# New step orders on all five engines of a two-layer, software-pipelined attention and expert kernel

### What is the reference?

```python
x = x + attn_a(layernorm(x))      # x: (32, 256, 128)
x = x + ffn(layernorm(x))
x = x + attn_b(layernorm(x), W)
x = x + ffn(layernorm(x))

def attn_a(x):                    # 16 heads of 8
    xc = xh - mean(xh, axis=1)    # over the tokens
    corr = softmax(einsum('bthd,bThd->bhtT', xc, xc))
    return einsum('bhtT,bThd->bthd', corr, xh)

def attn_b(x, W):                 # banded, one head
    s = where(abs(i - j) > 64, -1e9, x @ W @ x.T)
    return x + relu(softmax(s) @ x)

def ffn(x):
    z = rmsnorm(x, norm1_w)
    q, lat = rope(z @ Wq.T), layernorm(z @ Wdkv.T, ln_g, ln_b)
    k, v = rope(lat @ Wuk.T), lat @ Wuv.T
    x = x + softmax(causal(q @ k.T / sqrt(8))) @ v @ Wo.T
    z = rmsnorm(x, norm2_w)
    e = argmax(z @ gate_w.T + gate_b)
    return x + relu(z @ W1[e].T + b1[e]) @ W2[e].T + b2[e]   # 4 experts, 512 hidden
```

### What does the change do?

The four order lists are replaced. Each engine does the same steps for the same sequences in the same round, but in another order within the round; on TensorE this also gives other neighbours on the PSUM rings. The alias cmax for cq on VectorE is gone. The waits in the steps, the buffers, the LAG table and the arithmetic are as before.

```diff
--- before.py
+++ after.py
@@ -56,27 +56,23 @@
 BAND_ONLY = set("f_xz bzt bt bs bmax bexp bpt bra".split())
 
 ORDER_A = {
-    "pe": "cpv1 f0 cq0 cot1 f1 cq1 zt u0 f2 cq2 lat at u1 f3 cq3 q y u2 d0 f4 cq4 xc lt u3 fpv0 f5 cq5 k u4 d1 f6 xt fot0 "
-          "mt f7 v bzt hs u5 u6 d2 lg fpv1 ck0 ck1 bt u7 fot1 ck2 d3 ck3 cpv0 ck4 ck5 cot0",
-    "dve": "p_mom wtc1 cmax0 p_norm cmax1 cdiv1 f_mom cmax2 l_mom f_norm cmax3 l_norm y1 rq d0 cmax4 xc_cp wtf0 cmax5 rk d1 xm "
-           "fdiv0 d2 wtf1 route d3 fdiv1 wtc0 cdiv0",
-    "act": "f0 f1 zt u0 f2 at u1 f3 u2 f4 lt sqx u3 f5 u4 f6 xt mc v bzt sh f7 u5 u6 ck0 ck1 bt u7 ck2 ck3 ck4 ck5",
-    "pool": "p_rstd f_rstd l_rstd f_nat f_xz y_rms rqa acc rka csel0 csel1 csel2 xmid f_val csel3 csel4 csel5",
-    "sp": "xload qd fx kd md fs keep",
+    "pe": "f0 cpv1 cq0 f1 u0 cot1 f2 cq1 zt u1 cq2 at f3 u2 cq3 lat y d0 f4 q cq4 cq5 lt u3 k fpv0 xc xt u4 mt f5 d1 "
+          "f6 bzt fot0 u5 v f7 ck0 u6 ck1 fpv1 lg u7 ck2 d2 ck3 cpv0 hs fot1 ck4 ck5 bt cot0 d3",
+    "dve": "p_mom wtc1 cq0 p_norm cdiv1 f_mom cq1 cq2 l_mom cq3 y1 l_norm rq xm f_norm d0 cq4 cq5 rk wtf0 xc_cp d1 "
+          "fdiv0 wtf1 d2 route wtc0 fdiv1 cdiv0 d3",
+    "act": "f0 f1 f2 u0 zt at f3 u1 u2 f4 lt u3 u4 mc sqx f5 xt bzt f6 u5 v f7 ck0 ck1 u6 u7 ck2 ck3 sh ck4 ck5 bt",
+    "pool": "p_rstd f_rstd f_nat l_rstd y_rms rqa f_xz rka csel0 csel1 acc csel2 csel3 xmid csel4 f_val csel5",
+    "sp": "qd xload md kd fx fs keep",
 }
 ORDER_B = {
-    "pe": "cpv1 cq0 bs cot1 cq1 zt u0 cq2 lat at u1 cq3 bpt q y u2 d0 cq4 lt bra u3 cq5 k u4 d1 xt mt v u5 bzt u6 d2 lg bt "
-          "ck0 ck1 u7 ck2 d3 ck3 cpv0 ck4 ck5 cot0",
-    "dve": "p_mom wtc1 cmax0 p_norm bmax cdiv1 cmax1 f_mom cmax2 l_mom f_norm cmax3 l_norm y1 rq d0 cmax4 bra cmax5 rk d1 xm d2 "
-           "route d3 wtc0 cdiv0",
-    "act": "bexp zt u0 at u1 bpt u2 lt u3 u4 xt mc v bzt u5 u6 bt ck0 ck1 u7 ck2 ck3 ck4 ck5",
-    "pool": "p_rstd f_rstd l_rstd f_xz y_rms rqa acc rka xmid csel0 csel1 csel2 csel3 csel4 csel5",
-    "sp": "xload qd kd md keep",
+    "pe": "bs u0 cq0 cpv1 cq1 cot1 cq2 zt at u1 lat cq3 d0 q cq4 bpt u2 y cq5 lt u3 u4 k bra mt d1 u5 xt u6 ck0 u7 "
+          "lg bzt ck1 d2 ck2 d3 bt ck3 ck4 cpv0 ck5 v cot0",
+    "dve": "bmax p_mom cq0 wtc1 p_norm cdiv1 cq1 cq2 f_mom l_mom cq3 l_norm d0 rq f_norm cq4 y1 cq5 xm rk bra d1 d2 "
+          "route d3 wtc0 cdiv0",
+    "act": "bexp u0 zt u1 at bpt u2 lt u3 u4 mc u5 xt u6 ck0 ck1 u7 bzt ck2 bt ck3 ck4 ck5 v",
+    "pool": "p_rstd l_rstd f_rstd rqa f_xz y_rms acc csel0 xmid csel1 csel2 csel3 rka csel4 csel5",
+    "sp": "xload qd md kd keep",
 }
-for _order in (ORDER_A, ORDER_B):
-    _order["dve"] = _order["dve"].replace("cmax", "cq")
-
-
 def steps(engine, r):
 
     order = ORDER_A if r - LAG["first"] < B else ORDER_B
```

### What did one profiled run look like?

How to read it: one execution, slowest core, us unless ns; L and a number is a source line. 1 busy time by engine, 2 the same in 40 slices (tenths; PEclk the granted TensorE clock), 3 DMA queues, 4 the chain that set the end, 5 groups by cost and what they waited for, 6 DMA issues and landing times.

```text
span 3978.9 us, 67585 instructions
## 1 busy us (share of the span) xinstructions
PE 3670.1 (92%) x27488; PEld 2588.5 (65%) x27488; DVE 1520.4 (38%) x4708; ACT 1307.0 (33%) x2337; POOL 783.6 (20%) x1099
## 2 busy tenths in 40 slices
PE   7999999999999999999999998898988889888898
PEld 4566666666666666666666666666666666666666
DVE  2233333333333333333333444444444444444442
ACT  2233333333332333333333333333333333333332
POOL 1111111211111111111211222222222222222210
PEclk7677868888786887878787899999999999999988
DMA  2000000000000000000000000000000000000000
GB/s 64 14 10 11 16 9 13 13 12 15 11 16 9 11 16 11 16 9 15 12 11 13 12 9 12 12 12 12 11 12 11 11 12 12 12 12 12 9 9 5
DMA packets 68435, 52.47 MB, mean 13 GB/s; under 512 B 7680, under 2 KB 67360, under 8 KB 67872
## 3 DMA queue, kind: packets, MB, share of 16 engines
q1 hardware_dynamic: 68128, 48.14, 5.1%
HBM read 12.98 MB, written 8.39 MB: 5 GB/s over the span
## 4 chain that ended last, share of the span: by engine, by line
PE 83%; ACT 4%; DVE 3%; SPq 3%; issue 3%; DMA 2%; POOL 2%; ACTq 0%; DVEq 0%; POOLq 0%
PE side L730 43%; PE pair L730 36%; PE side L741 4%; ACT probs_c L507 3%; SPq L287 2%; DMA c_queries<-max_t 2%; POOL probs_c L414 2%; DVE acc L707 1%; ACT hidden L527 1%; DVE y_b L695 1%; DVE lat_n L555 1%; DVE xm L675 1%; SPq L293 0%; DMA f_queries<-shift_f 0%; DVE maxima L658 0%
## 5 line engine op out<-in xcount | busy, mean ns | idle before, releaser
L658 DVE TENSOR_REDUCE maxima<-pair 128x4 f32<-128x1024 f32 (+1 forms) x384 | 470.0, 1224 | 714.9 <-PE pair L730 713.8
L730 PE MATMUL side<-xm_t,w 128*128 128x256 f32 x2048 | 635.5, 443 | 0.0
L527 ACT ACTIVATE hidden<-side,b 128x256 f32<-128x256 f32 x1024 | 424.1, 471 | 634.8 <-PE side L730 634.2
L730 PEld LDWEIGHTS side<-w,hidden 128*128 128x128 f32 x4096 | 549.9, 212 | 59.3 <-ACT hidden L527 42.0
L730 PE MATMUL side<-w,hidden 128*128 128x128 f32 x4096 | 571.9, 299 | 15.5 <-ACT hidden L527 15.0
L730 PE MATMUL pair<-c_keys,c_queries 8*128 8x256 f32 (+1 forms) x4096 | 546.8, 402 | 0.0
L507 ACT ACTIVATE probs_c<-pair 128x1024 f32<-128x1024 f32 x384 | 379.4, 1022 | 493.4 <-PE pair L730 493.4
L414 POOL TENSOR_SCALAR_AFFINE_SELECT probs_c<-probs_c 128x512 f32<-128x512 f32 (+1 forms) x384 | 302.5, 788 | 1211.4 <-ACT probs_c L507 1211.4
L695 DVE TENSOR_TENSOR y_b<-side,b 128x256 f32<-128x256 f32 x256 | 108.7, 425 | 987.8 <-PE side L730 987.8
L730 PEld LDWEIGHTS side<-xm_t,w 128*128 128x128 f32 x2048 | 411.2, 221 | 103.4 <-issue 55.5
L730 PEld LDWEIGHTS pair<-c_keys,c_queries 8*128 8x128 f32 x4096 | 356.8, 216 | 163.4 <-issue 136.5
(11 more groups left out here) (124 smaller groups left out, 3201.1 us busy)
## 6 DMA issues: line engine op xcount, KB each, us to landing
c_queries<-qk SPq DMA_DIRECT2D x128, 64.0 KB
c_keys<-qk SPq DMA_DIRECT2D x128, 64.0 KB
x_in<-in_x SPq DMA_DIRECT2D x32, 128.0 KB, 2.2
f_keys<-x_ct SPq DMA_DIRECT2D x64, 64.0 KB
f_queries<-x_ct SPq DMA_DIRECT2D x64, 64.0 KB
layer_out<-acc_out SPq DMA_DIRECT2D x32, 128.0 KB, 1.8
x_in<-layer_out SPq DMA_DIRECT2D x32, 128.0 KB, 3.2
out_x<-acc_out SPq DMA_DIRECT2D x32, 128.0 KB, 3.4
```

The costliest lines, as they stand in the source:

```text
L527: last = nc.scalar.activation(hidden[:, e % 2, j, :], side(name, n)[:, i * T:(i + 1) * T], ACT.Relu, bias=b_1[:, e * J + j:e * J + j + 1])
L658: nc.vector.reduce_max(maxima[:, c, :].rearrange("p (i j) -> p i j", i=2)[:, :, j:j + nj], ps[:].rearrange("p i (j k) -> p i j k", j=nj), ...
L730: return nc.tensor.matmul(o, lhs_t, rhs, start=start, stop=stop, skip_group_check=over)
```

### How fast was the old version?

| | before |
|---|---|
| time, median of 3 runs | 3971.42 us (3945.45 to 3999.21) |
| profiled execution, its own time | 3980.6 us |
| its span in the profile | 3978.9 us |
| TensorE busy | 3670.1 us (92%) |
| VectorE busy | 1520.4 us (38%) |
| ScalarE busy | 1307.0 us (33%) |
| GpSimd busy | 783.6 us (20%) |
| mean granted TensorE clock | 0.839 |

### What happened to the run time?

Faster: a run takes 11.5% less time than it did.

| | before | after |
|---|---|---|
| time, median of 4 runs | 3972.44 us (3945.45 to 3999.21) | 3522.3 us (3490.9 to 3528.02) |
| ratio | 1 | 0.8851, 95% interval 0.8771 to 0.8931 |
| span in the profile | 3978.9 us | 3526.3 us |
| TensorE busy | 3670.1 us (92%) | 3478.0 us (99%) |
| mean granted TensorE clock | 0.839 | 0.875 |

What follows compares the result with a forecast made beforehand. TensorE was taken to bound the kernel; 130 us of idle time and 150 us of clock back gave 3971 - 280 = about 3690 us. Range: 3450 us if the clock held, 3890 if only waits shrank; adverse case 4070.

Steps and rivals of the forecast that it cites:

- TensorE sets the time.: Whole kernel: TensorE is busy without a gap outside its waits, 2042 of 2150 us in layer one, 1445 of 1600 in two.
- Both meet at the seam of a round: Idle time and lost clock meet around cpv1, where TensorE waits 1.94 us after ck5 and cot0 for GpSimd's last select.
- 20 slow microseconds: First layer, after the wait before cpv1: clock falls from 0.99 to 0.5, still 0.52 some 20 us later, TensorE fully busy.
- Half of the 263 us of idle time back.: TensorE's idle time, 108 + 155 us in the two layers: half of it, 130 us, was expected back.
- the earlier xm and the earlier transfer of the maxima: VectorE's xm and the maxima's transfer go earlier, to shorten TensorE's waits before xt and ck0; no size of its own.
- A quarter of the 595 us of clock.: Of at most 450 + 145 us lost to half-speed clock in the two layers, a quarter, 150 us, was expected back.
- the spreading of u0 to u2 among the score steps: Full 128-row steps u0 to u2 go among 8- and 9-row score steps f and cq, which hold the slow stretch.
- favourable case: If the clock held throughout the seam around cpv1, the time would be near 3450 us.
- The way to the other side,: New 3 us wait at f0 each round, clock as low as before: 3971 + 96 = 4070 us; slower had chance 0.10.

### Why was the prediction right, and where it was not?

The prediction forecast a gain of about 280 us, to 3690 us, in a range from 3450 to 3890 us. The kernel took 3522.3 us instead of 3972.44 us: the direction and the range held, the size was 450 us.

**The main cause.** The new orders took nearly all waits from TensorE, 255 of 263 us, and with them went 183 of the 574 us that it lost by running at a lower granted clock. That waits cost clock is shown with every step of the new orders in its place: a select repeated on GpSimd, so that TensorE waited 2 to 3 us per round, put the waits up from 8 to 157 us and the clock's loss from 391 to 806 us, and the kernel took 4067.54 us, more than before the change. In one round of that trace the clock reads 1.00 up to the wait and 0.50 for over 20 us behind it. What part of the 183 us the waits alone brought is not separated from the new order of the steps, which by itself seems to cost clock (see what stays open). The Trainium skill, "TensorE: Matmul & The Clock Gate", Part 1, says that TensorE's clock is set by how busy the engine has been recently; the falls in these waits, from 1.00 to 0.50, agree with it. Falls that come without a wait do not, if busy is the time that the profile shows: after the change the clock was at 0.50 in the first layer while TensorE was busy for 4.00 of 4 us.

**"TensorE sets the time."** Right. It is busy for 99% of the span after, and its waits and the clock's loss (busy time times what the granted clock lacks to 1, summed over the trace) account for 438 of 453 us between the profiles.

**"Both meet at the seam of a round", with d3 and f0, or v, bs, u0 and cq0, put ahead of cpv1 so that the select lands in time.** The wait's part was right: the waits for selects fell from 124.7 to 2.2 us (v stands just ahead of cot0 in the new list, not behind it, but still behind ck5). With the seam put back in the new orders the kernel took 3743.24 us, 221 us more, about half of it waits (104) and half clock (110). The clock's part held for the second layer, which lost 100 of these 110 us; the first, from which the prediction had its 20 slow microseconds, lost only 10. Nor was the seam all. In the old orders the seam's change alone brought only 3921.39 us, because in the first layer, with d2 moved from ahead of ck0 to behind ck2, ck0 came some 2 us sooner and waited for the maxima (76.4 us over the run, 14.7 before), where the clock then fell instead.

**"Half of the 263 us of idle time back."** Mis-sized: 255 us came back, not 130. The prediction named the earlier xm and the earlier transfer of the maxima but took them as a shortening. They go almost altogether (69.4 us to none, 14.7 to 2.1), and each weighs more than its wait: in the old orders with the seam changed, sending the maxima ahead of the operands of f took 264 us off (69 of waits), and VectorE's xm ahead of cq5 another 203 us (74 of waits). The prediction also passed over 49.2 us of waits for lat_n, VectorE's normalized latent. By the old lists q (the product for the queries) took over the side bank of lat in the second layer and so waited until VectorE had read it (39.8 of the 49.2 us); in the new ones q follows at on its bank, and the wait is gone. No run changed this alone.

**"A quarter of the 595 us of clock."** The term measured 183 us instead of 150, close in sum, but not by the way the prediction gave. It laid part of it to the spreading of u0 to u2 among the score steps. With u0 to u2 of the first layer moved together behind cq3, and all else new, the kernel took 3510.43 us, no difference from the new orders: that step failed. The old list had u0 and u1 among f and cq already, so there was little to spread. No row stood behind the quarter, so that the sum came close is in part luck. The prediction's favourable case, 3450 us if the clock held throughout the seam, missed in the same way: in the seam shown above the clock does hold at 1.00 now, but it falls elsewhere in the round.

**The way to the other side,** a new wait at f0 for the shift rows or at cpv1 behind f_val and xmid, did not come: the shift rows cost TensorE 13.3 us over the run, 9.8 of them in one wait, where it was 10.6 with one of 9.9, and the selects 2.2 us. It was also priced too low, at 96 us for 3 us in each of the first layer's rounds, as it left the clock as it was: with waits of 2 to 3 us per round put into the new orders, 73 us of them in the first layer brought 271 us of clock loss there.

**What stays open.** Without waits the clock still falls in the first layer: the new orders lose 325 us there with 2 us of waits, while the old orders with seam, maxima and xm changed lose 191 us with 1 us of waits, and are faster in all, 3454.95 us. So the order of the steps counts for the clock as well, and the new one is not the better in this; which steps do it was not tried. Nor is it shown why a wait before the same step, cpv1, takes much clock in one kernel (271 us for 73 us in the first layer with the repeated selects) and little in another (10 us for 55 us there with the seam put back).

### What carries over to other kernels?

Where one engine is busy throughout and its clock varies, price a wait on it by what it is and what the clock loses behind it: here a microsecond of wait, added or removed, moved the time by 2 to 4 us in four of the five runs that changed one (by 0.9 us in the fifth, the old orders with the seam alone changed), and by 1.8 us in the change as a whole. Give every result a step or two of other work between the signal and its use, on every engine that stands in the chain, and look after each move for the wait that it made elsewhere: d2 moved by a few places turned the first layer's wait into another of about the same length. When a whole schedule is replaced, find the few moves that carry it; here a handful of moved steps in the old lists gave more than the new lists did.

### What did the runs show of the hardware?

A busy TensorE was not enough for the full clock here. Before the change it was granted 0.50 to 0.52 for 20 us (1056 to 1076 us) in which it was busy for all of every 4 us, with score matmuls of 8 and 9 rows among its work. After the change it still fell in the first layer without a wait before it, from 1.00 at 1044 to 1048 us to 0.50 at 1052 to 1056 us, with TensorE busy for 4.00 us in each. The two levels, 1.2 and 2.4 GHz (0.50 and 1.00), show in the steps themselves: the same 32 matmuls of cpv1 took 2.79 us at the one and 1.51 us at the other.
